# Choosing four experts on VectorE: top-eight and match-and-replace in place of ranks from 16x16 comparisons

## What was changed

The two comparisons of 128x256 on DVE, the two POOL operations and the DVE reduction, each once per token tile, are replaced by one `max` (the eight largest of a row, in order) and one `match_replace` (each value of the eight is looked up in the row and overwritten by a marker) per token tile. Four constants above any score stand ahead of the 16 scores, so that the eight largest are these four and the four best experts. The chosen experts are where the row differs from its marked copy. The tables of steps go from seven items to three, at steps 0, 1 and 5; the whole of the choice and of the weights stands at step 5, and the store of the weights is issued by SP at step 5 in place of 19. POOL has no part in the routing any more. The group choice keeps its operations, on small buffers of its own.

```diff
--- before.py
+++ after.py
@@ -47,7 +47,10 @@
 PV_LAG, TURN_LAG = 11, 13
 ROWS_LEAD = 4
 OUT_STEPS = (6, 10, 11, 25, 26)
-ROUTE_STEPS = (0, 1, 1, 2, 5, 6, 19)
+ROUTE_STEPS = (0, 1, 5)
+FILL = (3.3e38, 3.2e38, 3.1e38, 3e38)
+NF = len(FILL)
+TAKEN = -3.3e38
 AHEAD = 13
 
 
@@ -229,7 +232,7 @@
         ident = sb("ident", [P, P])
         identb = sb("identb", [P, P], bf16)
         maskb = sb("maskb", [P, P], bf16)
-        lower = sb("lower", [P, E, E])
+        lower = sb("lower", [P, NG, NG])
         mhalf = sb("mhalf", [P, NT])
         tick = sb("tick", [P, 2])
 
@@ -267,11 +270,12 @@
         sbias = sb("sbias", [P, NT, E])
         t2 = sb("t2", [P, 6, NT * NG])
         gmask = sb("gmask", [P, NT, NG])
-        masked = sb("masked", [P, NT, E])
-
-        above = sb("above", [P, E, E])
-        equal = sb("equal", [P, E, E])
-        rank = sbias
+        masked = sb("masked", [P, NT, NF + E])
+        left = sb("left", [P, NT, NF + E])
+        top = sb("top", [P, NT, NF + TOPK])
+        above = sb("above", [P, NT, NG, NG])
+        equal = sb("equal", [P, NT, NG, NG])
+        chosen_sb = sbias
         cw = sb("cw", [P, NT, E])
         wsum = sb("wsum", [P, 2, NT])
 
@@ -285,6 +289,7 @@
         s_zero = sem("pool_zeroed")
         s_const = sem("constants_made")
         CONSTS = 6
+        s_fill = sem("routing_fillers_made")
         s_ones = sem("stack_ones_made")
         s_x = sem("x_loaded")
         s_xr = sem("residual_loaded")
@@ -315,10 +320,6 @@
         s_var = sem("variance_ready")
         s_rstd = sem("rstd_ready")
         s_x1 = sem("x1_ready")
-        s_pool = sem("pool_chain")
-        s_above = sem("rank_terms_ready")
-        s_rank = sem("ranks_ready")
-        s_compared = sem("experts_compared")
         s_cw = sem("expert_weights_ready")
         s_kept = sem("x1_stored")
         s_keptt = sem("x1t_stored")
@@ -426,7 +427,7 @@
                         n, made = use[("turn_x1", -1, 0, 0)]
                         after(sp, s_read[n], made)
                         sp.dma_start(x1t_dram[c], x1t[:, :]).then_inc(s_keptt, 16)
-                    elif kind == "route" and u == 6 and d == -2:
+                    elif kind == "route" and u == len(ROUTE_STEPS) - 1 and d == -2:
                         store_weights(c)
 
             load(s_w0, (wqkv[:, :], w_qkv), (wkr[:, :], w_krope), (wqr[:, :], w_qrope),
@@ -506,7 +507,7 @@
             pool.affine_select(out=maskb[:, :], in_=maskb[:, :], compare_op=ALU.is_ge, fill=HIDDEN, base=0,
                                pattern=[[-1, P]], channel_multiplier=1).then_inc(s_const, 1)
             pool.affine_select(out=lower[:, :, :], in_=lower[:, :, :], compare_op=ALU.is_ge, fill=1.0, base=0,
-                               pattern=[[-1, E], [1, E]], channel_multiplier=0).then_inc(s_zero, 1)
+                               pattern=[[-1, NG], [1, NG]], channel_multiplier=0).then_inc(s_zero, 1)
             pool.wait_ge(s_zero, 6)
             pool.memset(ks[96:P, :, :].bitcast(f32), 1.0).then_inc(s_ones, 1)
             pool.wait_ge(s_ones, 1)
@@ -546,15 +547,6 @@
                             pool.affine_select(out=part, in_=part, compare_op=ALU.is_ge, fill=0.0, base=0,
                                                pattern=[[0, part.shape[1]], [1, P]],
                                                channel_multiplier=-1).then_inc(s_msk, 1)
-                    elif kind == "route" and 2 <= u < 6:
-
-                        n = NT * c + u - 2
-                        after(pool, s_compared, n + 1)
-                        pool.tensor_tensor(out=equal[:, :, :], in0=equal[:, :, :], in1=lower[:, :, :],
-                                           op=ALU.mult).then_inc(s_pool, 1)
-                        after(pool, s_pool, n + 1)
-                        pool.tensor_tensor(out=above[:, :, :], in0=above[:, :, :], in1=equal[:, :, :],
-                                           op=ALU.add).then_inc(s_above, 1)
                     elif kind == "x1":
                         after(pool, s_var, c + 1)
                         pool.tensor_tensor(out=rstd[:, :], in0=ve[:, :], in1=mhalf[:, :], op=ALU.pow).then_inc(s_rstd, 1)
@@ -720,8 +712,11 @@
         @block.vector
         def _(dve):
             dve.memset(va[:, :, :], 1.0).then_inc(s_const, 1)
+            for n, fill in enumerate(FILL):
+                dve.memset(masked[:, :, n:n + 1], fill).then_inc(s_fill, 1)
+            dve.wait_ge(s_fill, NF)
             dve.wait_ge(s_w0, 16 * 5)
-            LINKS = {-2: 19, -1: 2}
+            LINKS = {-2: 21, -1: 2}
 
             linked = {}
 
@@ -840,43 +835,34 @@
 
                         gs = t2[:, 0, :].rearrange("p (n g) -> p n g", n=NT)
                         NG2 = [P, NT, NG, NG]
-                        gt, eq = (v[:, 0:NG, :].rearrange("p n (g f) -> p n g f", g=NG) for v in (above, equal))
+                        gt, eq = above[:, :, :, :], equal[:, :, :, :]
                         mine, other = gs.unsqueeze(3).to_broadcast(NG2), gs.unsqueeze(2).to_broadcast(NG2)
-                        after(dve, s_rank, NT * c)
                         dve.tensor_tensor(gt, other, mine, ALU.is_gt)
                         link(dve.tensor_tensor(eq, other, mine, ALU.is_equal), -2, c)
-                        link(dve.tensor_tensor(eq, eq, lower[:, 0:NG, 0:NG].unsqueeze(1).to_broadcast(NG2), ALU.mult), -2, c)
+                        link(dve.tensor_tensor(eq, eq, lower[:, :, :].unsqueeze(1).to_broadcast(NG2), ALU.mult), -2, c)
                         link(dve.tensor_tensor(gt, gt, eq, ALU.add), -2, c)
                         link(dve.tensor_reduce(gmask[:, :, :], gt, AX.X, ALU.add), -2, c)
                         link(dve.tensor_scalar(gmask[:, :, :], gmask[:, :, :], TOPG - 0.5, -3e38, ALU.is_gt, ALU.mult), -2, c)
-                        link(dve.tensor_tensor(masked[:, :, :].rearrange("p n (g e) -> p (n g) e", g=NG),
-                                               sbias[:, :, :].rearrange("p n (g e) -> p (n g) e", g=NG),
-                                               gmask[:, :, :].rearrange("p n g -> p (n g)").unsqueeze(2).to_broadcast([P, NT * NG, EG]),
+                        link(dve.tensor_tensor(masked[:, :, NF:].rearrange("p n (g e) -> p n g e", g=NG),
+                                               sbias[:, :, :].rearrange("p n (g e) -> p n g e", g=NG),
+                                               gmask[:, :, :].unsqueeze(3).to_broadcast([P, NT, NG, EG]),
                                                ALU.add), -2, c)
                     elif kind == "route":
-                        if u >= 3:
-
-                            n = NT * c + u - 3
-                            after(dve, s_above, n + 1)
-                            dve.tensor_reduce(rank[:, u - 3, :], above[:, :, :], AX.X, ALU.add).then_inc(s_rank, 1)
-                        if u < 6:
-
-                            n = NT * c + u - 2
-                            v = masked[:, u - 2, :]
-                            mine, other = v.unsqueeze(2).to_broadcast([P, E, E]), v.unsqueeze(1).to_broadcast([P, E, E])
-                            after(dve, s_rank, n)
-                            dve.tensor_tensor(above[:, :, :], other, mine, ALU.is_gt)
-                            dve.tensor_tensor(equal[:, :, :], other, mine, ALU.is_equal).then_inc(s_compared, 1)
-                    if kind == "route" and u == 6:
-
-                        after(dve, s_rank, NT * c + NT)
-                        link(dve.tensor_scalar(rank[:, :, :], rank[:, :, :], TOPK - 0.5, None, ALU.is_lt), -2, c)
-                        link(dve.tensor_tensor(rank[:, :, :], rank[:, :, :], sc[:, :, :], ALU.mult), -2, c)
-                        link(dve.tensor_reduce(wsum[:, 0, :], rank[:, :, :], AX.X, ALU.add), -2, c)
+                        dve.tensor_copy(tick[:, 0:1], mhalf[:, 0:1])
+                        for t in range(NT):
+                            a = dve.max(top[:, t, :], masked[:, t, :])
+                        link(a, -2, c)
+                        dve.tensor_copy(tick[:, 0:1], mhalf[:, 0:1])
+                        for t in range(NT):
+                            a = dve.match_replace(left[:, t, :], top[:, t, :], masked[:, t, :], TAKEN)
+                        link(a, -2, c)
+                        link(dve.tensor_tensor(chosen_sb[:, :, :], left[:, :, NF:], masked[:, :, NF:], ALU.not_equal), -2, c)
+                        link(dve.tensor_tensor(chosen_sb[:, :, :], chosen_sb[:, :, :], sc[:, :, :], ALU.mult), -2, c)
+                        link(dve.tensor_reduce(wsum[:, 0, :], chosen_sb[:, :, :], AX.X, ALU.add), -2, c)
                         link(dve.tensor_scalar(wsum[:, 0, :], wsum[:, 0, :], 1e-20, None, ALU.add), -2, c)
                         link(dve.reciprocal(wsum[:, 1, :], wsum[:, 0, :]), -2, c)
                         after(dve, s_keptw, 16 * c)
-                        dve.tensor_tensor(cw[:, :, :], rank[:, :, :], wsum[:, 1, :].unsqueeze(2).to_broadcast([P, NT, E]),
```

(1 more changed line is left out.)

## What the kernel has to compute

```python
logits = xf @ router_w.T                      # 8192 tokens x 16 experts
scores = sigmoid(logits)
sb = scores + correction_bias
grp_top = top_k(sb.reshape(S, 4, 4), 2)[0]    # the two best of each group of four
group_scores = grp_top.sum(axis=-1)
_, group_idx = top_k(group_scores, 2)         # two of the four groups stay
...
masked = where(score_mask > 0, sb, -inf)
_, topk_idx = top_k(masked, 4)                # four experts of the eight that are left
w = take_along_axis(scores, topk_idx, axis=1)
w = w / (w.sum(axis=-1, keepdims=True) + 1e-20)
combine = zeros((S, 16)).at[arange(S)[:, None], topk_idx].add(w)
```

## The kernel as it stood

| what | value |
|---|---|
| three timed runs | 1743.27, 1739.83, 1743.38 us (median 1743.27) |
| span of the profiled execution | 1744.7 us |
| PE busy | 1457.0 us (84%) |
| DVE busy | 1169.0 us (67%) |
| ACT busy | 686.8 us (39%) |
| POOL busy | 541.6 us (31%) |
| mean granted PE clock | 0.882 |
| chain that ended last, by engine | PE 38%, SP queue 18%, issue 15%, POOL 11%, DVE 8%, DMA 7% |

### One profiled run, no edit

The page is one execution under the profiler, slowest core; times in us unless marked ns, Lnnn a source line. Parts: engine busy times, 40 slices in busy tenths (PEclk is TensorE's granted clock), DMA queues, the critical chain, the costliest instruction groups (busy, mean ns, idle before and its releaser), DMA issues.

```text
span 1744.7 us, 29513 instructions
## 1 busy us (share of the span) xinstructions
PE 1457.0 (84%) x8992; PEld 974.9 (56%) x8992; DVE 1169.0 (67%) x2995; ACT 686.8 (39%) x1380; POOL 541.6 (31%) x899
## 2 busy tenths in 40 slices
PE   6597979797979797878788888888887777999998
PEld 3364646464646454545455555555554535777776
DVE  3465758585858585858586767677775656666665
ACT  2153525252635353535353444444443342222221
POOL 4223334343434343424243333334342332000000
PEclk7688979798979898979898989899887877999999
DMA  1425252515251415252524242424243411111111
GB/s 29 125 72 144 75 150 61 151 51 149 69 152 61 149 61 151 69 145 64 143 72 135 81 125 81 125 81 125 84 117 90 112 52 42 44 46 47 47 48 39
DMA packets 126023, 159.92 MB, mean 92 GB/s; under 512 B 17264, under 2 KB 59472, under 8 KB 125968
## 3 DMA queue, kind: packets, MB, share of 16 engines
q1 hardware_dynamic: 125968, 159.23, 32.4%
HBM read 19.20 MB, written 13.11 MB: 19 GB/s over the span
## 4 chain that ended last, share of the span: by engine, by line
PE 38%; SPq 18%; issue 15%; POOL 11%; DVE 8%; DMA 7%; ACT 2%; POOLq 0%; DVEq 0%; ACTq 0%
SPq L415 17%; PE psum L1144 5%; PE psum L1060 4%; PE psum L1023 4%; PE psum L1043 4%; DMA qs<-lo 4%; DMA qs<-rows 3%; PE psum L1106 3%; PE psum L1107 2%; PE psum L1108 2%; POOL probs L546 2%; POOL equal L553 2%; PE psum L1009 2%; POOL feat L530 2%; POOL above L556 2%
## 5 line engine op out<-in xcount | busy, mean ns | idle before, releaser
L780 DVE TENSOR_REDUCE nm<-psum 128x1 f32<-128x512 f32 (+2 forms) x768 | 357.1, 504 | 228.7 <-PE psum L1025 227.3
L650 ACT ACTIVATE probs<-psum 128x512 f32<-128x512 f32 x640 | 369.6, 597 | 309.1 <-PE psum L1043 300.2
L1023 PE MATMUL psum<-ks,qs 120*128 120x512 f32 (+3 forms) x1024 | 351.9, 388 | 106.0 <-DMA qs<-lo 74.0
L1043 PE MATMUL psum<-qs,ks 122*128 122x512 f32 (+3 forms) x1024 | 345.7, 401 | 71.0 <-DMA qs<-rows 69.7
L1023 PEld LDWEIGHTS psum<-ks,qs 120*128 120x128 f32 x1024 | 220.6, 215 | 121.6 <-issue 112.5
L1043 PEld LDWEIGHTS psum<-qs,ks 122*128 122x128 f32 x1024 | 183.2, 211 | 113.0 <-issue 85.5
L1025 PE MATMUL psum<-maskb,identb 128*128 128x128 bf16 x1024 | 241.4, 245 | 0.0
L1060 PE MATMUL psum<-probs,va 128*32 128x512 f32 (+3 forms) x2048 | 184.0, 508 | 9.7 <-POOL probs L546 8.9
L546 POOL TENSOR_SCALAR_AFFINE_SELECT probs<-probs 128x256 f32<-128x256 f32 (+1 forms) x384 | 174.8, 487 | 0.1
L1025 PEld LDWEIGHTS psum<-maskb,identb 128*128 128x128 bf16 x1024 | 106.8, 104 | 121.6 <-issue 92.2
L541 POOL TENSOR_TENSOR tick<-mhalf 128x1 f32<-128x1 f32 x128 | 24.9, 195 | 370.2 <-ACT probs L650 370.1
(11 more groups left out here) (137 smaller groups left out, 2195.0 us busy)
## 6 DMA issues: line engine op xcount, KB each, us to landing
ks<-hi SPq DMA_DIRECT2D x224, 160.0 KB
qs<-hi SPq DMA_DIRECT2D x224, 160.0 KB
ks<-lo SPq DMA_DIRECT2D x112, 160.0 KB
qs<-lo SPq DMA_DIRECT2D x112, 160.0 KB
ks<-hi SPq DMA_DIRECT2D x64, 80.0 KB
qs<-hi SPq DMA_DIRECT2D x64, 80.0 KB
xn<-in_x SPq DMA_DIRECT2D x16, 256.0 KB, 5.0
xr<-in_x SPq DMA_DIRECT2D x16, 256.0 KB, 5.0
```

The costliest lines, as they stand in the source:

```text
L650: act.activation(probs[:, (u // 2) % 2, PS * (u % 2) + k, :], psum[:, 4 + m % 2, :], ACT.Exp, scale=SCALE).then_inc(s_exp, 1)
L780: a = dve.tensor_reduce(nm[:, g % 2, qt, h:h + 1], psum[:, MAX_BANKS[m % 3], c0:c0 + (qt + 1) * P], AX.X, ALU.max, negate=True)
L1023: pe.matmul(dst, qs[0:3 * FD, 2 * u + i, qt * P:qt * P + P], ks[0:3 * FD, 2 * u + i, 0:w], start=True, stop=False)
L1043: a = pe.matmul(psum[:, 4 + m % 2, c0:c0 + w], ks[0:3 * FD + 2, h, kt * P:kt * P + P], qs[0:3 * FD + 2, h, kt * P:T], start=True, stop=True)
```

## On the chip

Run time went up by 3.2%.

| | before | after |
|---|---|---|
| median | 1743.33 us (4 runs, 1739.83 to 1750.7) | 1802.72 us (4 runs, 1798.34 to 1805.99) |
| ratio | | 1.0325, 95% interval 1.030 to 1.035 |
| span of the profiled execution | 1744.7 us | 1801.7 us |
| PE busy | 1457.0 us | 1488.1 us |
| DVE busy | 1169.0 us | 1120.4 us |

The account below looks back on a forecast made before the run. The prediction took VectorE to hold a nearly full PE from 691 to 740 us of each turn, and PE to bound the second stage. Half of VectorE's saving, 1.4 us in about 14 turns, gave 1743.3 - 19 = 1724 us, range 1706 to 1744.

Parts of the forecast that it names:

- the sum: VectorE work removed against added per turn: gains about 2.9 us, half reaching PE, 19 us over about 14 turns.
- The forecast of a gain: Whole kernel: 1743.3 - 19 = 1724 us, faster given 0.76.
- the other side: Block of about 2.8 us at step 5 lengthens PE's step 6 wait by 2 us: +10 us, 1753; slower 0.12.
- VectorE's saving: In the stretch from 691 to 740 us of a turn, VectorE gains about 2.9 us a turn.
- its own terms of 1.0 and 1.5 us: Step 5 on VectorE: four `max` and four `match_replace` at 1.0 us, 2.5 at most; the moved weights about 1.5 us.
- the full part of a turn: From 691 to 740 us: PE nearly full, VectorE holds it; 3.9 us of removed VectorE work lies there.
- a pair of comparisons of 0.76 us in idle time: One of four removed comparison pairs per turn, about 0.76 us, runs while VectorE would be idle.
- The next step: Half of VectorE's saving should reach PE: 1.4 us in each of about 14 turns, 19 us.
- the two idle times from which the prediction had counted: PE's idle time in two stretches of the 691 to 740 us part, 1.79 and 1.21 us, as limit on PE's gain.
- The strongest opposite case: Step 5 block lengthens PE's 1.6 us wait at step 6 by 2 us, not won back: 1753 us; slower 0.12.

## Review

### Why the prediction was wrong: two moves to step 5, one on SyncE and one on VectorE

**The main cause.** The kernel is 57 us slower because the change, along with the new operations, moved two things from step 19 to step 5 of each turn of the pipeline. The store of the expert weights in SyncE's program cost 49 us: with that store alone put back at step 19 the kernel took 1755.11 us, 1.0044 times the kernel before, in place of 1.0325. The weights' arithmetic on VectorE cost 42 us more: with that put back at 19 too the kernel took 1714.54 us, 0.9802 times the kernel before. What is left in that kernel, the top-eight and match-and-replace operations in one piece at step 5 in place of comparisons spread over steps 1 to 6, and no routing on GpSimd, is a gain of 2.0% (35 us). The three are steps from one kernel to the next, so -35 + 42 + 49 = 56 us holds by the way they are taken and is no check on them.

**The step that failed: the sum had no term for the two moves to step 5.** The prediction looked at VectorE and PE and treated the move of the weights as work that only changes its place. The forecast of a gain held nothing against the move of the store or against the longer block on VectorE, which it named only as the other side. Of the two, it had not thought of the store at all: it left out that SyncE runs its program in order, and that behind the store stand six stacking transfers, DMA that puts heads of the sequence in hand into PE's operands. SyncE waited 7.9 us a turn for the weights, ScalarE's copy into the buffer that these transfers read then waited 3.8 us a turn for them, and PE waited 2.1 us a turn for ScalarE's exponentials behind that copy (63.2, 30.3 and 16.8 us in 8 turns). Against the kernel with the store back at step 19 a turn was 3.4 us longer: 1.8 us more idle time of PE, and 1.6 us longer for the same matmuls, at a granted clock of 0.85 in place of 0.87. Three runs bear the wait out. With the store only two steps later than 5, just behind those transfers, the kernel took 1761.21 us (ratio 1.0071). With the store at step 19 but the bare wait left at 5 it took 1793.39 us (1.0257), so about three quarters of the store's 49 us are shown to be the wait and not the transfer. And in the kernel before, with its old routing, a wait of 4.8 us a turn at the same place cost 27 us (1.0155).

**VectorE's saving was near the count.** The prediction put the block of the choice and the weights at 2.8 us, though its own terms of 1.0 and 1.5 us add up to 2.5, and it measured 2.84 us: 1.28 us for the choice, with four top-eight operations in 0.41 us and four match-and-replace in about 0.7, and 1.56 us for the weights. It put VectorE's saving in the full part of a turn at 2.9 us, besides a pair of comparisons of 0.76 us in idle time. VectorE's busy time fell by 48.6 us in all, 3.0 us for each of 16 sequences, so about 2.3 us of it in the full part. That is a little less than forecast and explains none of the loss. The next step, that a half of this reaches PE and gives 19 us, holds only where nothing else moves: with the store and the weights at step 19 a turn was 1.2 us shorter than before (84.3 against 85.5 us) and the kernel 35 us faster. PE's wait for VectorE's subtraction of the feature parts, 1.2 us a turn in the kernel before, was 0.1 us there. That is one of the two idle times from which the prediction had counted. In the changed kernel it was as short, but the two moves cost more than it gave.

**The strongest opposite case was named and had about its size for that part alone.** The prediction said that the block just ahead of a wait of 1.6 us at step 6 could lengthen it by 2 us, for 1753 us. The wait went to 3.3 us, and with the store's part taken away the kernel took 1755.11 us (8 us more than before, by the ratio of 1.0044, where the prediction's case had 10 us). That the sum came so near is partly luck, as both of its terms were too small: it had a loss of 28 us against a gain of 19 us, and the runs showed about 42 us for the weights in the block against 35 us. The prediction gave slower 12% and weighed the sum of VectorE's work more than how much of it stands in one piece. In a turn of 85 us of the kernel before VectorE was busy for 61.8 us, so there is room in the sum. But the reduction whose result PE transposes at step 6 stands directly behind the routing work in VectorE's program, and PE stalls until it is done: with 1.12 us of routing work ahead of it (before) the stall was 1.59 us, with 1.37 us (weights elsewhere) 1.87 us, and with the whole block of 2.84 us it was 3.32 us, about one us of stall for each us of block.

**The clock added to the price of the stall.** Around the stall of 3.32 us the granted clock was 0.52 over 5 us, near the lower of its two levels (1.2 of 2.4 GHz), and then 0.80; with the stall of 1.87 us it was 0.66 and then 1.00; in the kernel before, with 1.59 us, it stayed at 1.00. From the start of the stall the same matmuls took 10.20 us with the stall of 3.32 us and 7.70 us with that of 1.87; of the 2.50 us between them 1.45 are idle time and 1.05 slower matmuls. The Trainium skill, page "TensorE: Matmul & The Clock Gate", Part 1: The HAM clock gate, says that the clock is throttled by default and that activity releases it. The trace agrees: the clock was down at the end of the stall (0.52), and it rose while PE worked without a pause (busy 5.00 of the next 5 us at 0.80, and then 1.00).

**It isn't only the place ahead of step 6.** I thought so after the first runs, and moved the whole block to step 9, with the store at 19. The kernel took 1776.22 us (1.0171), slower still than with the block at step 5: PE's waits for the row maxima went from 26.7 to 4.3 us in 8 turns, and 22 us of waits for VectorE's subtraction of the feature parts came up in their place. PE was idle no longer than with the block at step 5 (13.8 against 14.6 us in a turn), but the same matmuls kept it busy 2.0 us longer, at a granted clock of 0.85 in place of 0.87: the further loss is slower matmuls. So the block of 2.84 us costs at both places tried. A shorter block at step 9 wasn't tried.

**What stays open.** 0.7 of the 2.8 points of the store isn't explained by the wait alone, though the intervals of the two ratios (0.6 and 0.25 points to each side) nearly cover it. The gain of the new operations shows in PE's shorter wait for VectorE, but VectorE itself waited 13.8 us in 8 turns for GpSimd's part of the routing before, and how much of the gain is VectorE's shorter work and how much the end of these waits wasn't separated.

### What to carry to other kernels

Where an engine's program moves, look at what stands behind the moved instruction on its own queue: an issue that waits is a wait for all that follows it, however small its transfer is. In a software pipeline, look which result PE needs next from the same engine, and keep the side work directly ahead of it short; the sum of an engine's work can fall while the longest piece grows. When an operation is replaced, keep the old table of steps first, time that, and move steps as a second change.

### What the runs showed of the hardware

- A top-eight of 20 f32 elements on 128 partitions took 165 ns, and four in a row ended in 0.41 us. A match-and-replace shows as two instructions, a load of the eight values (81 ns) and the replacement (164 ns), one pair every 0.15 us; the Trainium skill, page "VectorE: DVE Perf Modes", section "Two Vector instructions with no wait between them", counts this pair as two instructions, and the trace agrees.
- A 512-column matmul of one shape took 0.73 us behind a stall of 3.3 us and 0.45 us some 4 us later, with nothing changed but the granted clock.
- SyncE issued a stacking transfer every 0.78 us (2.33 us for three), and the transfers behind a wait in its program went out after it: a hold cost 0.3 to 0.4 us of a turn for each us (1.9 us at a hold of 4.8, 3.4 at 7.9 with the store, 2.1 at 8.0 without it).
